# A retention and mixture-of-experts layer: first step reordered, root spreading on GpSimd, the sum transposed beside the roots

**Trace summary.** One profiled execution on the slowest core, in us unless ns is written; L12 is line 12 of the kernel. 1 busy time (PEld: TensorE's weight loads), 2 busy tenths in 40 slices (PEclk: granted clock), 3 DMA queues, 4 the chain that ended last, 5 costly groups with the idle time before them and its releaser, 6 DMA issues.

```text
span 284.6 us, 8898 instructions
## 1 busy us (share of the span) xinstructions
PE 268.1 (94%) x3614; PEld 210.4 (74%) x3614; DVE 212.5 (75%) x505; ACT 184.9 (65%) x306; POOL 208.2 (73%) x205
## 2 busy tenths in 40 slices
PE   7999886869999999999999999999999999999993
PEld 5675665658886788778886788778886788788882
DVE  2879258695859956795959956795959769997781
ACT  2566557545794677665794677665794577587770
POOL 2246949787887978968887978969887858585542
PEclk9999999979999999999999999999999999999999
DMA  7438064021240240403440240102520251143102
GB/s 231 149 99 260 14 215 149 2 70 54 107 136 13 81 173 13 150 7 119 141 142 10 78 172 17 76 11 90 167 74 2 79 176 21 65 152 123 61 0 76
DMA packets 13576, 26.86 MB, mean 94 GB/s; under 512 B 1120, under 2 KB 6496, under 8 KB 13536
## 3 DMA queue, kind: packets, MB, share of 16 engines
q1 hardware_dynamic: 13536, 26.30, 27.4%
HBM read 24.07 MB, written 2.23 MB: 92 GB/s over the span
## 4 chain that ended last, share of the span: by engine, by line
PE 53%; POOL 15%; DVE 12%; issue 9%; ACT 6%; DMA 3%; POOLq 1%; DVEq 0%; ACTq 0%; SPq 0%
POOL act_lo L1125 11%; PE h_ps L346 7%; PE h_ps L348 6%; PE h_ps L347 6%; PE y_ps L367 5%; PE y_ps L361 5%; PE y_ps L362 5%; PE bank L500 4%; DVE attn L677 3%; DVE spread L756 3%; DVE root L752 3%; PE bank L512 3%; POOL r_denom L1086 2%; ACT act_f L981 2%; PE bank L522 2%
## 5 line engine op out<-in xcount | busy, mean ns | idle before, releaser
L1125 POOL TENSOR_TENSOR act_lo<-act_f,act_hi 128x512 fp32r<-128x512 f32 x112 | 145.7, 1325 | 49.6 <-ACT act_f L981 40.9
L773 DVE SCALAR_TENSOR_TENSOR act_s<-h_ps,scale 128x1024 f32<-128x1024 f32 x64 | 77.7, 1216 | 28.4 <-issue 15.5
L976 ACT ACTIVATE act_hi<-act_s 128x1024 fp32r<-128x1024 f32 x64 | 68.5, 1070 | 32.1 <-DVE act_s L773 31.8
L981 ACT ACTIVATE act_f<-act_s 128x1024 f32<-128x1024 f32 x64 | 67.8, 1060 | 0.0
L346 PE MATMUL h_ps<-x_hi,w_lo 128*128 128x512 f32 x128 | 54.4, 425 | 1.9 <-DVE attn L677 1.0
L361 PE MATMUL y_ps<-act_hi,w_lo 128*128 128x512 f32 x128 | 52.4, 409 | 0.0
L348 PE MATMUL h_ps<-x_hi,w_hi 128*128 128x512 f32 x128 | 51.2, 400 | 0.0
L347 PE MATMUL h_ps<-x_lo,w_hi 128*128 128x512 f32 x128 | 50.9, 398 | 0.0
L362 PE MATMUL y_ps<-act_hi,w_hi 128*128 128x512 f32 x128 | 50.5, 395 | 0.0
L367 PE MATMUL y_ps<-act_lo,w_hi 128*128 128x512 f32 x128 | 40.3, 396 | 0.1
L346 PEld LDWEIGHTS h_ps<-x_hi,w_lo 128*128 128x128 f32 x128 | 24.3, 190 | 10.4 <-issue 3.4
(11 more groups left out here) (123 smaller groups left out, 398.2 us busy)
## 6 DMA issues: line engine op xcount, KB each, us to landing
scale<-scratch SPq DMA_DIRECT2D x32, 512.0 KB, 4.1
x_t_in<-x_tr SPq DMA_DIRECT2D x8, 256.0 KB, 4.7
x_all<-x SPq DMA_DIRECT2D x8, 256.0 KB, 4.6
out<-out_sb SPq DMA_DIRECT2D x8, 256.0 KB, 4.0
scale<-w SPq DMA_DIRECT2D x1, 768.0 KB, 5.0
cst<-constants SPq DMA_DIRECT2D x1, 417.0 KB, 4.8
cst<-constants SPq DMA_DIRECT2D x1, 296.0 KB, 5.4
cst<-constants SPq DMA_DIRECT2D x1, 260.0 KB, 2.8
```

Source lines behind the costliest of these rows:

```text
L773: nc.vector.scalar_tensor_tensor(out=act_s[:, u % 2], in0=h_ps[:, u % 2], scalar=0.0, in1=scale[:, f % 2, e].unsqueeze(1).to_broadcast([P, ...
L976: nc.scalar.activation(act_hi[:, u % 4], act_s[:, u % 2], ACT.Square).then_inc(act_hi_ready, 1)
L981: nc.scalar.activation(act_f[:, u % 2], act_s[:, u % 2], ACT.Square).then_inc(act_f_ready, 1)
L1125: nc.gpsimd.tensor_tensor(act_lo[:, u % 4, n], act_f[:, u % 2, n], act_hi[:, u % 4, n].bitcast(F32), ALU.subtract).then_inc(pool_low_ready, 1)
```

**Old kernel.**

- time, median of 3 runs: 288.34 us (287.51 to 290.0)
- profiled execution: time, span: 286.49 us, 284.6 us
- TensorE matmul busy (PE): 268.1 us, 94%
- VectorE (DVE): 212.5 us, 75%
- GpSimd (POOL): 208.2 us, 73%
- ScalarE (ACT): 184.9 us, 65%
- the chain that ended last: PE 53%, POOL 15%, DVE 12%, issue 9%, ACT 6%, DMA 3%

**Computes.**

```python
x = L0_attn_hidden_states                          # (2, 2048, 128), float32
x = x + retention(layernorm(x), Wq, Wk, Wv) @ Wo   # 8 heads, chunks of 64
x = x + experts(layernorm(x), Wg, W1, W2)

# retention, for each chunk:
attn  = einsum('bhid,bhjd->bhij', qc, kc) * D
o     = einsum('bhij,bhje->bhie', attn, vc) + einsum('bhid,bhde->bhie', qc * decay_q, S)
S_new = decay_s * S + einsum('bhjd,bhje->bhde', kc * decay_k, vc)

# experts: the top 2 of 8, hidden width 256
probs = softmax(x @ Wg); top_w, top_i = top_k(probs, 2)
top_w = top_w / (sum(top_w) + 1e-8); combine = sum(one_hot(top_i) * top_w)
h = square(relu(einsum('td,edh->teh', x, W1)))
y = einsum('teh,ehd->ted', h, W2); out = einsum('te,ted->td', combine, y)
```

**Change tried.** The roots of tile 0 are turned (transposed) in `y_ps` as before, those of tile 1 in `bank0`, later ones in the upper half of `bank2`. The sum `x2` of tiles 2 to 7 is turned in `bank0` in slot 11, behind the state updates and the roots, where before it was turned in `bank1` in slot 2. The multiplications that make `root` and `spread` go from VectorE to GpSimd; the reduction to `combine_r` stays on VectorE. In step 0 the roots are turned in slot 14 and several engines' work is put in another order. The first scale load waits for the stored roots alone.

```diff
-        def root_bank(s):
-            return y_ps[:] if s == 0 else bank0[:]
+        def root_place(s):
+            return (y_ps[:, 0:P], bank0[:, 0:P])[s] if s < 2 else bank2[:, TILE // 2:TILE // 2 + P]
+
+        def turned_bank(s):
+            return bank1[:] if s < 2 else bank0[:]
...
             def load_scale(s, j):
-                if j == 0 and s == 0:
-                    sp.wait_ge(av_done, 2)
-                elif j == 0 and s == 1:
+                if j == 0 and s == 1:
...
             def project_k(s):
                     pe.wait_ge(root_t_ready, s - 1)
+                    pe.wait_ge(x_hi_ready, s - 1)
...
             def project_v(s):
-                    pe.wait_ge(x_hi_ready, s)
+                    if s == 2:
+                        pe.wait_ge(x_hi_ready, s)
...
             def outputs_within(s, groups):
                     pe.wait_ge(update_ready, 2 * (s + 1))
+                    if s >= 3:
+                        pe.wait_ge(root_t_ready, s)
...
             def transpose_x2(s):
                 pe.wait_ge(x2_ready, s + 1)
+                if s >= 2:
+                    pe.wait_ge(attn_ready, PAIRS * min(s + 2, TILES))
                 for g in range(GROUPS):
-                    last = pe.transpose(bank1[:, P * g:P * (g + 1)], x_all[:, s % X_RING, g, 0:P], ident)
+                    last = pe.transpose(turned_bank(s)[:, P * g:P * (g + 1)], x_all[:, s % X_RING, g, 0:P], ident)
...
             def slot(f, n):
-                    if n == 2:
-                        transpose_x2(p)
...
-                if p < TILES and n == 11:
+                if p < TILES and n == (14 if f == 0 else 11):
                     transpose_roots(p)
+                if 2 <= p < TILES and n == 11:
+                    transpose_x2(p)
...
             w1_product(0, 0)
-            w1_product(0, 1)
-            transpose_roots(0)
             outputs_within(1, (0, 1))
             project_k(2)
+            transpose_roots(0)
+            w1_product(0, 1)
             outputs_within(1, (2, 3))
...
             w1_product(0, 3)
+            w1_product(0, 4)
             project_v(2)
-            w1_product(0, 4)
             w2_product(0)
...
             def mask_updates(s):
                 for c in range(2):
+                    if s >= 3 and c == 1:
+                        dve.wait_ge(root_t_ready, s)
...
             def mark_chosen(s):
                 ranked(3)
+                dve.wait_ge(spread_step, SPREAD_STEPS * s)
...
-            def spread_roots(s):
-                dve.wait_ge(r_denom_ready, s + 1)
-                dve.wait_ge(expd_ready, s + 1)
-                nc.vector.tensor_tensor(root[:], half_expd[:], ...
-                nc.vector.tensor_tensor(
-                    spread[:].rearrange("p g k e -> p (g k) e"), ...
+            def combine(s):
+                dve.wait_ge(spread_step, SPREAD_STEPS * (s + 1))
                 if s >= 1:
                     dve.wait_ge(root_t_done, s)
                 nc.vector.tensor_reduce(combine_r[:], ...
...
                 if f == 0:
                     scale_h(f, 1)
+                    scale_h(f, 2)
                     decay_q(a)
-                    scale_h(f, 2)
                     statistics(p, 1)
                     rank_experts(p)
-                    mark_chosen(p)
...
                 scale_h(f, 3)
                 low(u + 2)
-                if 1 <= f and p < TILES:
-                    spread_roots(p)
+                if f == 0:
+                    mark_chosen(p)
+                elif p < TILES:
+                    combine(p)
...
                 if f == 0:
                     add_chosen(p)
-                    spread_roots(p)
                 scale_h(f, 5)
...
                 scale_h(f, 6)
                 low(u + 5)
+                if f == 0:
+                    combine(p)
...
# ScalarE
                 if f == 0:
                     high_x(p)
+                    square(u)
                     mask_q(a)
-                    square(u)
                     square(u + 1)
                     copy_v(a)
+                    exponentiate(p)
                     square(u + 2)
-                    exponentiate(p)
                 else:
                     square(u)
                     if a < TILES:
                         copy_k(a)
-                    if p < TILES:
-                        high_x(p)
...
                 square(u + 4)
                 if p < TILES:
                     copy_roots(p)
+                if 2 <= p < TILES:
+                    high_x(p)
                 square(u + 5)
...
# GpSimd
+            def spread_roots(s):
+                pool.wait_ge(r_denom_ready, s + 1)
+                pool.wait_ge(expd_ready, s + 1)
+                nc.gpsimd.tensor_tensor(root[:], half_expd[:], ...
+                pool.wait_ge(spread_step, SPREAD_STEPS * s + 1)
+                pool.wait_ge(rank_step, RANK_STEPS * (s + 1))
+                if s >= 1:
+                    pool.wait_ge(combine_ready, s)
+                nc.gpsimd.tensor_tensor(
+                    spread[:].rearrange("p g k e -> p (g k) e"), ...
...
                 if f == 0:
                     low(u)
-                    low(u + 1)
                     root_variance(p, 1)
                     shift_logits(p)
-                    low_x(p)
+                    low(u + 1)
                     low(u + 2)
-                    root_denominators(p)
                 else:
...
                         shift_logits(p)
-                        low_x(p)
                     low(u + 1)
                     if p < TILES:
                         root_denominators(p)
+                        spread_roots(p)
                     low(u + 2)
                 low(u + 3)
+                if f == 0:
+                    root_denominators(p)
+                    spread_roots(p)
+                    low_x(p)
                 low(u + 4)
+                if 2 <= p < TILES:
+                    low_x(p)
```

More of the change, by code:

```diff
@@ L537, in transpose_roots @@
                     pe.wait_ge(attn_ready, PAIRS * min(s + 2, TILES))
-                pe.transpose(root_bank(s)[0:EXPERTS * GROUPS, 0:P], combine_r[:].rearrange("p e g -> p (e g)"),
+                pe.transpose(root_place(s)[0:EXPERTS * GROUPS], combine_r[:].rearrange("p e g -> p (e g)"),
                              ident).then_inc(root_t_done, 1)
@@ L819, in _ @@
             mask_updates(1)
-            spread_roots(0)
+            combine(0)
             scan_states(1)
@@ L952, in high_x @@
                     act.wait_ge(out_ready, s - SUM_RING + 1)
-                nc.scalar.copy(x_sum[:, s % SUM_RING], bank1[:]).then_inc(x_sum_ready, 1)
+                nc.scalar.copy(x_sum[:, s % SUM_RING], turned_bank(s)).then_inc(x_sum_ready, 1)
                 if s >= X2T_RING:
                     act.wait_ge(h_done, EXPERTS * (s - X2T_RING + 1))
-                nc.scalar.copy(x_hi[:, s % X2T_RING], bank1[:]).then_inc(x_hi_ready, 1)
+                nc.scalar.copy(x_hi[:, s % X2T_RING], turned_bank(s)).then_inc(x_hi_ready, 1)
             def exponentiate(s):
@@ L969, in copy_roots @@
                     act.wait_ge(root_stored, DMA * s)
-                nc.scalar.copy(combine_t[:], root_bank(s)[0:EXPERTS * GROUPS, 0:P]).then_inc(root_t_ready, 1)
+                nc.scalar.copy(combine_t[:], root_place(s)[0:EXPERTS * GROUPS]).then_inc(root_t_ready, 1)
             def square(u):
@@ L1086, in root_denominators @@
                 nc.gpsimd.tensor_tensor(r_denom[:], denom[:, 2], minus_half[:], ALU.pow).then_inc(r_denom_ready, 1)
+            def spread_roots(s):
+                pool.wait_ge(r_denom_ready, s + 1)
+                pool.wait_ge(expd_ready, s + 1)
+                nc.gpsimd.tensor_tensor(root[:], half_expd[:], r_denom[:].unsqueeze(2).to_broadcast([P, GROUPS, TOP]),
+                                        ALU.mult).then_inc(spread_step, 1)
+                pool.wait_ge(spread_step, SPREAD_STEPS * s + 1)
[3 more added lines that the diff above has]
+                nc.gpsimd.tensor_tensor(
+                    spread[:].rearrange("p g k e -> p (g k) e"), chosen[:].rearrange("p g k e -> p (g k) e"),
+                    root[:].rearrange("p g k -> p (g k)").unsqueeze(2).to_broadcast([P, GROUPS * TOP, EXPERTS]),
+                    ALU.mult).then_inc(spread_step, 1)
             def low_x(s):
@@ L1139, in _ @@
             root_denominators(0)
+            spread_roots(0)
             pool.wait_ge(combine_ready, 1)
```

**After the run.** Change in run time: -3.1%.

The kernel after takes 279.31 us (median; 278.93 to 280.86) against 288.22 us before (287.51 to 290.0): a ratio of 0.9693, interval 0.9644 to 0.9741, so 7.5 to 10.3 us less. The forecast was 282.8 us, 280.2 to 286.2.

What follows compares the result with a forecast made beforehand. TensorE was taken to bound the kernel, with only the first step having much to give: 3.6 + 1.7 + 1.5 = 6.8 us, less 1.3 us back, net 5.5 us, so 282.8 us, range 280.2 to 286.2.

Steps and rivals of the forecast that it cites:

- The wait of 3.61 us for the roots: First step, TensorE ahead of the transposition of tile 1's roots: the 3.6 us wait and its slow clock should nearly vanish.
- Its smaller terms: First step: 1.5 us from scores starting earlier, 1.7 us from the slow clock, and 1.3 us given back.
- The scores: First step: TensorE's wait for `scale_h` ahead of the scores ends some 1.5 us earlier, partly by the first scale load.
- The slow clock: First step, TensorE behind the wait for the roots: granted clock 0.94, so 6% of 29 us, about 1.7 us gained.
- What is given back: 1.3 us lost: GpSimd runs root denominators, spread and low half of x ahead of expert 4's `low`; second-step scales may be late.
- late scales: Second step: its scales may land late because the first step is shorter; part of the 1.3 us estimated back.
- TensorE does the same work: Later steps: the turned sum only moves from slot 2 to slot 11, so no gain was counted there.
- The feared side effects: Five steps: ScalarE's square delays masks, then TensorE, some 1.5 us each; first step only moves its wait; 290 us, slower 0.05.

**Why the forecast had the direction right and the size too small.**

**Main cause of the gain.** Two separate things, which add up. In the first step TensorE no longer stands still for the routing of tile 1 (the choice of its experts and their weights); that is mostly the new order. In the later steps it no longer waits for VectorE, and that is the move of the two small multiplications (`root` and `spread`, here called the spread) to GpSimd alone. In measured time the new order alone took 4.2 us off (287.37 to 283.16 us), the spread on GpSimd alone 4.7 us (to 282.63 us), and the whole change 8.9 us (288.22 to 279.31 us). The traces show where, with the kernel before as the zero; the first step is taken from the transposition of tile 1's sum to the output projection of tile 2, the five later ones from there to the output projection of tile 7:

| us less than before | first step (32.68) | five later steps (160.27) |
|---|---|---|
| the order of the first step alone | 5.18 | -1.20 |
| the spread on GpSimd alone | 1.61 | 2.25 |
| both, the transposed sum left in slot 2 | 5.77 | 2.16 |
| the whole change | 5.83 | 1.78 |

In the first step the first two rows sum to more than the whole, because both shorten the same wait, that for the roots (the square roots of the tokens' expert weights).

The forecast said that TensorE sets the time, that only the first step has much to give, and that it gives 5.5 us net; the later steps were put at nothing.

- **The first step: right.** Forecast 5.5 us, measured 5.83 us. TensorE's idle time in it fell from 6.69 us (32.68 - 25.99) to 1.89 us (26.85 - 24.96), and its busy time by 1.03 us, with the granted clock at 1.00 instead of 0.95. The wait of 3.61 us for the roots vanished, as said. With the roots of tile 1 asked for three slots earlier again (slot 11) and their reduction moved ahead to match, a wait of 3.90 us stood there and the kernel took 283.05 us.
- **Its smaller terms: two errors that nearly cancel.** The scores (the products of queries and keys) were put 1.5 us earlier; they start 9.37 us behind the transposed sum of tile 1 (49.96 - 40.59) instead of 11.50 us (49.32 - 37.82), so 2.1 us. The slow clock was put at 1.7 us; six matmuls behind the wait started every 0.43 instead of 0.23 us, about 1.2 us. What is given back was put at 1.3 us, and 1.35 us is found: a new wait of 0.93 us for a low half, and 0.42 us in the second step (32.03 us, where the third took 31.61 us). But in the trace the 0.42 us does not come from late scales: in the second step VectorE's decayed queries began 0.86 us later than in the third (76.32 - 67.44 against 107.49 - 99.47), and the projection of the values, which waits for them, 0.33 us later (77.10 - 67.44 against 108.80 - 99.47).
- **The later steps: wrong, the step that failed.** "TensorE does the same work" there was taken to mean the same time, since it was busy 31.79 of 32 us. But it waited once in each of five steps, 0.21 us, for VectorE's first decayed scores (scores times the decay mask), and started from a standstill after it. With the spread alone moved to GpSimd, each of those steps took 31.61 us or less instead of 32.05 us, 2.25 us in all. The whole change gains 1.78 us there, since its second step gives 0.42 us back. With this missing term the forecast would have been 281.0 instead of 282.8 us, and the range, moved with it, 278.4 to 284.4 us, which holds the measured 279.31 us.
- **The feared side effects: as forecast.** The masks that now wait for copied roots took 0.79 instead of 0.66 us per pair in the third step, and TensorE shows no wait for them in the later steps. With the transposed sum put back in slot 2 the kernel took 278.9 us, no different from 279.31 us within the spread of the runs.

How a wait of 0.21 us costs 0.44 us a step can be read in the rows. The timeline of VectorE, GpSimd and TensorE before, third step:

```profile
117.39 1.25 DVE L752 TENSOR_TENSOR root<-half_expd,r_denom 128x8 f32<-128x8 f32 x1 [0.87 <-POOL r_denom L1086]
118.67 1.26 DVE L756 TENSOR_TENSOR spread<-chosen,root 128x64 f32<-128x64 f32 x1
119.97 0.28 DVE L763 TENSOR_REDUCE combine_r<-spread 128x32 f32<-128x64 f32 x1
120.17 0.68 DVE L677 TENSOR_TENSOR attn<-h_ps,cst 128x512 f32<-128x512 f32 x1
...
117.33 3.77 POOL L1125 TENSOR_TENSOR act_lo<-act_f,act_hi 128x512 fp32r<-128x512 f32 x3
...
120.16 0.63 PE L367 MATMUL y_ps<-act_lo,w_hi 128*128 128x512 f32 x2
120.99 0.47 PE L346 MATMUL h_ps<-x_hi,w_lo 128*128 128x512 f32 x1 [0.21 <-DVE attn L677]
```

And after, VectorE and TensorE:

```profile
114.52 0.27 DVE L763 TENSOR_REDUCE combine_r<-spread 128x32 f32<-128x64 f32 x1 [1.53 <-POOL spread L1099]
115.71 0.69 DVE L684 TENSOR_TENSOR attn<-h_ps,cst 128x512 f32<-128x512 f32 x1 [0.91 <-PE h_ps L467]
...
116.63 0.63 PE L368 MATMUL y_ps<-act_lo,w_hi 128*128 128x512 f32 x2
117.10 0.39 PE L347 MATMUL h_ps<-x_hi,w_lo 128*128 128x512 f32 x1
117.33 0.39 PE L348 MATMUL h_ps<-x_lo,w_hi 128*128 128x512 f32 x1
```

Before, the decayed scores stand behind root and spread in VectorE's order, end at 120.85 us and release the product at 120.99 us. After, they end at 116.40 us, 0.7 us ahead of the product at 117.10 us. Of the 0.44 us that a middle step lost (32.05 to 31.61), 0.21 us was idle time and 0.23 us was busy time (31.84 to 31.61). The busy part has two pieces. The pair of matmuls ahead of the wait is booked 0.63 us; in the running stream the product starts 0.47 us behind the pair's start, while its end is still booked, but before, the pair ran out first: about 0.15 us. And behind the wait the second matmul of the product starts 0.31 us after the first (120.99 to 121.30) instead of 0.23 us (117.10 to 117.33): 0.08 us. A busy share therefore hid half of the loss. The Trainium skill, Perfetto Trace Analysis, section Identifying the Most-Contended Engine, calls matmul busy time a poor measure of how near TensorE is to its limit; this trace agrees, with 31.84 of 32.05 us busy and 0.44 us still to be had.

**What stays open.** The traces explain 7.6 us (5.83 + 1.78) of a measured 8.9 us (interval 7.5 to 10.3). Each trace is one execution. The rest may lie ahead of the first step or behind the last matmuls, where single executions differ too much to tell. The time to the start of the first step lay between 36.47 and 40.59 us in three kernels with the same instructions there; the time behind the last pair of matmuls was 4.96 us before and 3.94 to 4.03 us in all the other kernels, in one of which nothing behind the first step had been changed. The first scale load, which no longer waits for the outputs of tile 1, acts mostly ahead of these stretches and was not tried by itself. That the new order alone lengthens the second step by 1.2 us is read from its trace: GpSimd, busy 30.48 us there instead of 26.71 us, began the denominators of the roots 1.22 us later in the step, and TensorE then waited 1.33 us instead of 0.21 us for the decayed scores behind them. No run tried to take GpSimd's work out of that step.

**What to carry to other kernels.**

Count the starts from a standstill, not the busy share: here a wait of 0.21 us that came back in every step cost 0.44 us each time, and five of them were 2.2 of 8.9 us. Small operations can be worth moving even where their engine is busy 75% of the time, when they stand in its order ahead of an operation that another engine waits for. And in a first step without earlier work to fill in, ask for a result of a long chain (statistics, ranking, exponentials, roots) as late as its consumer allows.

**What the runs showed of the hardware.**

The same small multiplication (`root`) took over seven times as long on VectorE while GpSimd worked as while it did not. The operations on the tile `root` before, then after (duration in ns: min, median, max):

```profile
L752 DVE TENSOR_TENSOR root<-half_expd,r_denom x8: 166/1250/1259, 28.0 to 243.2; 128x8 f32<-128x8 f32 x8
L756 DVE TENSOR_TENSOR spread<-chosen,root x8: 224/1258/1300, 28.2 to 244.5; 128x64 f32<-128x64 f32 x8
```

```profile
L1093 POOL TENSOR_TENSOR root<-half_expd,r_denom x8: 202/203/203, 31.4 to 238.0; 128x8 f32<-128x8 f32 x8
L1099 POOL TENSOR_TENSOR spread<-chosen,root x8: 293/295/296, 31.6 to 238.2; 128x64 f32<-128x64 f32 x8
```

The 166 and 224 ns are those of the first tile, at 28.0 us, when no GpSimd instruction ran. In the third step before (its rows stand above), GpSimd ran three subtractions in 3.77 us, 1.26 us each, and `root` and `spread` lasted 1.25 and 1.26 us beside them; the reduction, with one input in SBUF, kept its 0.28 us, and so did the decayed scores, with one input in PSUM, their 0.68 us. So each of the two cost VectorE one whole GpSimd instruction. The Trainium skill, SBUF — State Buffer, section Who interferes with whom, says that a VectorE instruction with two inputs in SBUF contends with a GpSimd instruction that reads SBUF, and one with at most one such input outside the two-port modes does not; all these rows agree. On GpSimd itself the pair took 0.5 us, so the move cost GpSimd a fifth of what it saved VectorE.

The clock: behind the wait of 3.61 us before, and of 3.90 us with the roots asked for in slot 11 again, matmuls started every 0.43 us instead of 0.23 us, about half the rate (the lower of the clock's two levels, 1.2 and 2.4 GHz); after the wait of 0.5 us with the new order alone the clock stayed at 1.00. The length of a wait did not decide it by itself: behind the wait of 2.20 us ahead of the scores, before, the clock stayed at 1.00, while behind one of 1.73 us, with the multiplications alone moved to GpSimd, matmuls ran at full rate at first and then started every 0.43 us from 59.22 us on, 1.16 us after that wait had ended.
